# Four transformer blocks in one program: in the second attention a fill moves behind the turning of the maxima, and the next group's query moves from fills 2 and 3 to fills 4 and 5

## The chip, the cores and the metric

The kernel runs on one core of a Trainium2 chip. The metric is the device time of one execution in microseconds. Before the change three runs took 1568.33, 1568.34 and 1569.67 us; their median is 1568.34 us. Every matrix, vector and activation instruction runs on its own engine: TensorE (PE in the profile), VectorE (DVE), ScalarE (ACT) and GpSimd (POOL); transfers are issued by SyncE (SP).

## The reference

Sixteen batch elements of `x` (100 rows of 256) pass through four blocks one after the other, each of which also attends to a context `ctx` (361 rows of 256 per element). Cut to what matters, with `mha` standing for attention with softmax and an output projection:

```python
# block 0: 16 heads of 16
x = ln1(x + mha(x, x, x, causal=True))          # stage s0
x = ln2(x + mha(x, ctx, ctx, causal=False))     # stage c0, the second attention
x = ln3(x + gelu(x @ W1 + b1) @ W2 + b2)        # f0
# block 1: 4 heads of 64
x = x + mha(x, x, x);   x = x + swiglu(x)       # s1, f1
x = x + mha(x, ctx, ctx); x = x + swiglu(x)     # c1, f2
# block 2: 8 heads of 32, RMS norms, a gated recurrence over the 100 rows beside the attention
x = x + h_seq + mha(q, ctx, ctx) + 0.1 * v;  x = x + ffn(rms(x))   # c2, ft
# block 3
a = softmax(x @ ctx.T) @ ctx;  x = tanh(concat(x, a) @ W + b) + x
```

Each `ln` is a layer norm over the 256 features: subtract the mean, divide by the root of the variance, then gain and bias.

## The kernel before

The residual stream is held transposed, features on partitions, in two chunks of 128. Batch elements are taken one by one inside an attention stage; projections of the residual stream (queries, output projection, layer norm) are done for a group of four elements at a time, 400 columns. So c0 has 16 elements in 4 groups.

For one element of c0 the steps are these. Eight score tiles in bf16 (tokens T0 to T7) are made only for the row maxima, which VectorE reduces. The 128 maxima columns are turned by one small transpose on TensorE (token X), and VectorE copies them into rows, negated (`max_rows`). Six rounds of scores in fp32 (R0 to R5) have the maxima added by a small matmul, ScalarE takes the exponential into `probs`, and two products (P0, P1; P0 of an element is the token p0) multiply them with the values and sum the denominators. V0 to V2 make the values of the next element and K0, K1 the keys of the element after the next. The tokens n0 and n1 are the normalising on VectorE.

The order of the work is written out by hand: `ORDER["c0"]` (line 146) is a string of tokens, and all engines walk through the same string for each element (`pe_attention`, `act_attention`, `dve_attention`). Each engine takes from a token the part that is its own: for X, TensorE has the transpose and VectorE the copy, while ScalarE has nothing. TensorE works ahead: in the element b the tokens T, X and V are those of b + 1, K those of b + 2.

The token F is a fill. It takes the next piece of the work of a group out of generators (`pe_fill`, `act_fill`, `dve_fill`), which run in step on the three engines. There are three F per element, so twelve per group. Two things lie in them. One is the end of the group before (`pe_post`, `pe_chain` and their counterparts): output projection and layer norm. The other is the query of the next group (`pe_pre`, `act_pre`), two halves of 128 features, which starts `PRE_AT["c0"]` fills late and takes one half per fill; the last group has no next query in this stage. Before the change the fills of a group of c0 are, counted from 1:

| fill | TensorE | VectorE | ScalarE |
|---|---|---|---|
| 1 | output half 0 | add it to the residual | |
| 2 | output half 1, query half 0 | add it to the residual | drain query half 0 |
| 3 | query half 1 | sum of the two halves | drain query half 1 |
| 4 | mean product | centring, two operations | |
| 5 | | | squares, two operations |
| 6 | | sum of the squares | |
| 7 | variance product | | root |
| 8 | | reciprocal and scaling | |
| 9 | | | gain and bias |
| 10 to 12 | | | |

Fills 3, 6, 9 and 12 are those that stand last in an element, beside X.

Results in PSUM: the wide tiles (T, R, K) take pairs of banks out of three pairs in turn. All else (V, projections, mean, variance, the turning, the values' product P0) takes banks 6 and 7 in turn (`lin["c0"]`, class `Ring`). A use waits until the bank's last use, two before it in this order, was drained: V and the query halves by ScalarE, the output halves, the mean and the turning by VectorE, the variance by ScalarE's root, and the values' product by the normalising.

The queries go to `pool_masks` on GpSimd, which makes two masked copies per element, up to three elements ahead of their use by the score tiles.

Of the kernel before, what the change touches and what calls it, by code (L numbers as in the profile page):

```python
# [118 lines left out]
for a in ATT.values():  # L119
# [23 lines left out]

ORDER = {
# [5 lines left out]
}  # L150
POST_AT = {"s0": 3, "c0": 0, "s1": 2, "c1": 0, "c2": 6}
PRE_AT = {"s0": 11, "c0": 1, "s1": 4, "c1": 3, "c2": 1}
NORM_OF = {"s0": "n1", "c0": "n2"}
AFTER = {"f0": "c0", "f1": "s1", "f2": "c1"}
FINAL = ("c2", B - 1)
# [44 lines left out]
def build(nc, book, x_in, ctx_in, vec_in, const_in, src_in, w0_in, w1_in, w2_in, tw_in, out, spill):  # L200
    known = book.known
    with ExitStack() as ctx:
# [466 lines left out]
        def later(slots, part):  # L669
            for _ in range(slots):  # L670
                yield
            yield from part
# [59 lines left out]
        def pe_pre(pe, t, g):  # L732
            for which in ("q", "k") if ATT[t]["self"] else ("q",):
                for m in range(DC):
                    if t == "c2":
                        yield from pe_query(pe, t, g, m, which)
                    else:
                        for _ in pe_query(pe, t, g, m, which):
                            pass
                        yield  # L740
# [12 lines left out]
        def pe_fill(pe, t, g):  # L753
# [10 lines left out]
            if g + 1 < NG:  # L764
                parts.append(later(PRE_AT[t], pe_pre(pe, t, g + 1)))
            elif t == "s0":
# [473 lines left out]
        def act_pre(act, t, g):  # L1240
            for which in ("q", "k") if ATT[t]["self"] else ("q",):
                for m in range(DC):
                    if t == "c2":
                        yield
                    act_query(act, t, g, m, which)
                    yield
# [11 lines left out]
        def act_fill(act, t, g):  # L1258
# [11 lines left out]
            if g + 1 < NG:  # L1270
                parts.append(later(PRE_AT[t], act_pre(act, t, g + 1)))
            elif t == "s0":
# [1008 lines left out]
```

## Time and profile before

| what | number |
|---|---|
| profiled execution, device time | 1566.5 us |
| its span, first to last instruction | 1564.8 us |
| median of three runs | 1568.34 us |
| TensorE matmul busy | 1476.2 us (94%) |
| VectorE busy | 787.8 us (50%) |
| ScalarE busy | 668.4 us (43%) |
| GpSimd busy | 263.6 us (17%) |
| mean granted clock of TensorE | 0.987 |

A stage is read by its own part of the timeline: c0 runs from about 191 to 445 us. A line of the timeline has the start, the duration, the engine, the line of the program and the operation with what it writes and reads, how many instructions of the kind are merged in it, and in brackets the idle time of the engine before it with what ended it. Matmuls overlap in their pipeline, so the time that a product holds TensorE is read from its start to the start of the next one and not from its duration. The lines of the program that matter: L443 are projections and mean or variance products (told apart by what they read: `q_then_o` the output projection, `x_resid` the query, `t` the mean and variance, `ctx_t` the values V), L493 the keys K, L528 the score tiles T, L559 the turning X, L585 and L589 the rounds R, L629 the product with the values. On VectorE L1515 are the maxima, L1526 the copy of the turned maxima, L1584 the residual, L1619 the centring, L1630 and L1637 the two sums. On ScalarE L1097 drains a query half into `q_then_o`, L1175 takes exponentials, L1125 and L1129 copy the keys twice, L1146 the values, L1190 squares.

### The profile page before, as it was taken

To read this page: it belongs to the slowest core of one execution; us is meant where nothing else is said; L and a number is where in the kernel's file an instruction comes from. 1 tells how busy PE (TensorE), PEld (TensorE's weight loads), DVE (VectorE), ACT (ScalarE), POOL (GpSimd) and SP (SyncE) were. 2 spreads that over 40 slices of the span, in tenths; PEclk is the share of its full clock that TensorE was granted. 3 is DMA by queue.
4 is the path that set the end of the run, shared out by engine and by line. 5 is a ranking of instruction groups with operands and counts; after the bars stand their busy time and mean duration, and the time that the engine had idled before them with its cause. 6 is when DMAs were issued, how large, how long until landed. Compare 5 with 4: busy or idle time off the path is not lost.

```text
span 1564.8 us, 28689 instructions
## 1 busy us (share of the span) xinstructions
PE 1476.2 (94%) x12202; PEld 947.2 (61%) x12202; DVE 787.8 (50%) x1599; ACT 668.4 (43%) x1401; POOL 263.6 (17%) x443
## 2 busy tenths in 40 slices
PE   9888899898989999999999999999899999989998
PEld 8555565555555556555677765554566666655576
DVE  1677777867724266211233332324677777752132
ACT  2565556656545343111244432225544444443343
POOL 1433301010000000000022220000244544510000
PEclk9999999999989999999999999999899999999999
DMA  4311000000000020000200000000000000020032
GB/s 161 104 53 46 11 28 2 2 1 2 2 28 1 0 82 1 21 0 0 81 1 1 1 1 27 0 1 7 27 2 2 2 2 2 2 80 0 1 96 61
DMA packets 19562, 36.85 MB, mean 24 GB/s; under 512 B 2058, under 2 KB 17386, under 8 KB 18282
## 3 DMA queue, kind: packets, MB, share of 16 engines
q1 hardware_dynamic: 19434, 35.01, 6.7%
q8 instruction: 96, 1.57, 0.4%
q14 instruction: 32, 0.26, 0.1%
HBM read 33.36 MB, written 1.64 MB: 22 GB/s over the span
## 4 chain that ended last, share of the span: by engine, by line
PE 84%; DVE 9%; ACT 6%; issue 1%; DVEq 0%; ACTq 0%
PE psum L443 38%; PE psum L835 11%; PE psum L493 8%; PE psum L589 6%; PE psum L629 5%; ACT probs L1175 3%; DVE maxima L1515 3%; PE psum L585 3%; PE psum L528 2%; PE psum L940 2%; PE psum L968 1%; DVE t L1643 1%; PE psum L949 1%; PE psum L933 1%; PE psum L981 1%
## 5 line engine op out<-in xcount | busy, mean ns | idle before, releaser
L1515 DVE TENSOR_REDUCE maxima<-psum 100x2 f32<-100x722 f32 (+3 forms) x332 | 245.5, 760 | 109.7 <-PE psum L528 92.9
L443 PE MATMUL psum<-x_resid,weights 128*128 128x400 f32 x832 | 293.4, 503 | 3.7 <-ACT probs L1175 1.7
L443 PEld LDWEIGHTS psum<-x_resid,weights 128*128 128x128 f32 x832 | 156.5, 191 | 121.3 <-issue 3.8
L1175 ACT ACTIVATE probs<-psum 128x800 f32<-128x800 f32 (+3 forms) x224 | 168.0, 787 | 100.1 <-PE psum L589 99.4
L835 PE MATMUL psum<-weights 128*128 128x400 f32 x512 | 174.8, 499 | 0.7 <-DVE maxima L1515 0.7
L443 PE MATMUL psum<-weights,ctx_t 128*128 128x256 f32 (+1 forms) x576 | 155.6, 394 | 1.3 <-DVE max_rows L1526 0.7
L835 PEld LDWEIGHTS psum<-weights 128*128 128x128 f32 x512 | 97.2, 190 | 75.1 <-DVE maxima L1515 0.8
L493 PE MATMUL psum<-ctx_t,weights 128*128 128x361 f32 x384 | 137.5, 483 | 2.1 <-DVE weights L1770 0.8
L1097 ACT ACTIVATE weights<-psum 128x400 f32<-128x400 f32 (+2 forms) x80 | 37.9, 475 | 205.5 <-PE psum L443 205.4
L443 PEld LDWEIGHTS psum<-weights,ctx_t 128*128 128x128 f32 (+1 forms) x576 | 99.1, 184 | 41.3 <-issue 9.1
L629 PE MATMUL psum<-probs,values 128*32 128x100 f32 (+5 forms) x3328 | 113.1, 255 | 2.7 <-ACT q_then_o L1097 1.8
L1146 ACT ACTIVATE values<-psum 128x256 f32<-128x256 f32 (+2 forms) x176 | 67.7, 385 | 110.4 <-PE psum L443 75.3
L1999 POOL TENSOR_TENSOR q_masked_bf<-q_then_o,ones 128x200 bf16<-128x200 f32 x48 | 25.2, 528 | 504.8 <-ACT q_then_o L1097 442.6
L1770 DVE TENSOR_TENSOR weights<-psum,weights 128x400 f32<-128x400 f32 x64 | 36.8, 575 | 134.2 <-PE psum L443 117.9
L629 PEld LDWEIGHTS psum<-probs,values 128*32 128x32 f32 (+5 forms) x3328 | 86.2, 115 | 25.2 <-issue 19.9
L589 PE MATMUL psum<-q_masked,keys 32*128 32x200 f32 (+4 forms) x1408 | 97.8, 335 | 0.0
L493 PEld LDWEIGHTS psum<-ctx_t,weights 128*128 128x128 f32 x384 | 70.2, 194 | 35.1 <-issue 6.7
L1097 ACT ACTIVATE weights<-psum,vectors 128x400 f32<-128x400 f32 x80 | 45.9, 592 | 93.8 <-PE psum L443 92.6
L589 PEld LDWEIGHTS psum<-q_masked,keys 32*128 32x128 f32 (+4 forms) x1408 | 80.4, 181 | 0.2
L528 PE MATMUL psum<-keys_bf,q_masked_bf 32*100 32x361 bf16 (+1 forms) x448 | 68.9, 349 | 9.8 <-ACT probs L1175 6.2
L1526 DVE TENSOR_TENSOR max_rows<-psum,constants 128x400 bf16<-128x400 f32 (+1 forms) x80 | 39.0, 488 | 75.8 <-PE psum L559 75.2
L585 PE MATMUL psum<-max_rows,ones_bf 32*128 32x400 bf16 (+5 forms) x448 | 55.5, 345 | 18.5 <-DVE maxima L1515 11.3
(163 smaller groups left out, 2117.1 us busy)
## 6 DMA issues: line engine op xcount, KB each, us to landing
weights<-in_w SPq DMA_DIRECT2D x2, 3072.0 KB, 10.3
staged<-in_ctx SPq DMA_DIRECT2D x32, 128.0 KB, 2.1
values<-in_ctx SPq DMA_DIRECT2D x32, 128.0 KB, 2.2
weights<-in_w SPq DMA_DIRECT2D x3, 1024.0 KB, 5.1
weights<-in_src SPq DMA_DIRECT2D x1, 2368.0 KB, 13.4
weights<-in_w SPq DMA_DIRECT2D x1, 2048.0 KB, 8.0
weights<-in_tw SPq DMA_DIRECT2D x2, 1024.0 KB, 5.2
staged<-in_ctx SPq DMA_DIRECT2D x16, 105.0 KB, 2.1
```

Source lines behind the costliest of these rows:

```text
L443: i = nc.tensor.matmul(PS[0:rows, bk, 0:n], lhs, rhs, start=k == 0, stop=k == len(terms) - 1)
L493: i = nc.tensor.matmul(PS[:, bk + m, 0:C], w(WN[t][1], c, m * P, (m + 1) * P), CT[:, b, c, :], start=c == 0, stop=c == DC - 1)
L528: i = nc.tensor.matmul(PS[0:S, bk + d, 0:C], queries_bf(t, b, i0 + d, c, e), keys_bf(t, b, i0 + d, c, e), start=True, stop=True)
L585: nc.tensor.matmul(PS[0:kn, bk, 0:len(of) * n], ONEB[rows, 0:kn], maxima.unsqueeze(2).broadcast_to([a["tile"], c1 - c0, chunks, n]), start ...
L589: i = nc.tensor.matmul(PS[0:kn, bk, m * n:(m + 1) * n], keys_of(t, b, i0 + d, c, a["keys"][kc][0], kn), queries_of(t, b, i0 + d, c), start ...
L629: mm = nc.tensor.matmul(PS[head_rows(t, i, e), bk, o:o + S], lhs, probs_of(t, b, i, c, kc, kn, e), start=kc == 0, stop=kc == lastk)
L835: i = nc.tensor.matmul(PS[:, bk, 0:N], w(wd, k, m * P, (m + 1) * P), hidden[:, k, :], start=k == 0, stop=k == 7)
L1097: nc.scalar.activation(out, PS[0:rows, bank(use), 0:n], func, **kw).then_inc(act_results, mark("act", point or f"{use} out"))
L1146: nc.scalar.activation(dst, src, ACT.Copy).then_inc(act_results, mark("act", f"{use} out"))
L1175: nc.scalar.activation(PT[0:kn, k % PROBS_KEPT, :, 0:n], PS[0:kn, bk:bk + 2, 0:n], ACT.Exp).then_inc(act_results, mark("act", f"{t} p{b} { ...
L1515: nc.vector.reduce_max(top, src, AX).then_inc(dve_results, mark("dve", f"{t} m{b} {j}"))
L1526: nc.vector.tensor_tensor(MB[:, b % 2, 0:n * S].rearrange("p (s q) -> p s q", s=n), PS[:, bank(f"{t} mt{b}"), 0:S].unsqueeze(1).broadcast_ ...
```

## The change

Two entries are edited. In the string of c0 the last F and X change places, so the 3rd, 6th, 9th and 12th fill of a group stand behind X. The next group's query starts three fills late in place of one, so its halves are in fills 4 and 5, in the element after the one that had them in fills 2 and 3. Nothing is computed otherwise.

```diff
-    "c0": "T0 T1 T2 n0 P1 n1 R0 R1 V0 R2 R3 T3 V1 T4 R4 R5 T5 F T6 T7 F K0 V2 K1 F X p0",
+    "c0": "T0 T1 T2 n0 P1 n1 R0 R1 V0 R2 R3 T3 V1 T4 R4 R5 T5 F T6 T7 F K0 V2 K1 X F p0",
...
-PRE_AT = {"s0": 11, "c0": 1, "s1": 4, "c1": 3, "c2": 1}
+PRE_AT = {"s0": 11, "c0": 3, "s1": 4, "c1": 3, "c2": 1}
```

## Rows read from the trace of the kernel before

**Rows 1.** The page, chain that ended last: share of the span by engine.
```profile
PE 84%; DVE 9%; ACT 6%; issue 1%; DVEq 0%; ACTq 0%
```

**Rows 2.** Busy us by stretch between turnings: length, PE, PEld, DVE, ACT, POOL, clock, DMA, GB/s.
```profile
191.39:209.19 17.80, 16.71 (x146) 10.25 (x145) 11.88 (x18) 9.89 (x18) 1.66 (x2) 1.00 0.17 60
...
319.05:337.82 18.77, 18.03 (x210) 11.48 (x209) 11.88 (x18) 9.90 (x18) 1.66 (x2) 1.00 0.01 2
337.82:353.23 15.41, 13.76 (x197) 8.94 (x195) 11.62 (x18) 8.88 (x16) 1.66 (x2) 1.00 0.01 1
...
383.30:399.38 16.08, 15.34 (x202) 9.97 (x201) 11.88 (x18) 8.29 (x15) 1.66 (x2) 1.00 0.00 1
399.38:414.12 14.74, 13.69 (x196) 8.94 (x195) 11.62 (x18) 9.31 (x17) 0.00 (x0) 1.00 0.01 3
```

**Rows 3.** Timeline, TensorE and ScalarE, end of the ninth element (third group's first).
```profile
330.10 0.36 PE L528 MATMUL psum<-keys_bf,q_masked_bf 32*100 32x361 bf16 x4
...
330.39 1.61 PE L443 MATMUL psum<-q_then_o,weights 128*128 128x400 f32 x4
...
331.84 1.51 PE L443 MATMUL psum<-x_resid,weights 128*128 128x400 f32 x4
...
336.48 1.51 PE L443 MATMUL psum<-x_resid,weights 128*128 128x400 f32 x4
...
337.82 0.25 PE L559 MATMUL psum<-constants,maxima 100*128 100x100 f32 x1
338.02 0.59 ACT L1097 ACTIVATE q_then_o<-psum,vectors 128x400 f32<-128x400 f32 x1 [0.33 <-PE psum L443]
...
338.67 1.24 PE L629 MATMUL psum<-probs,values 128*32 128x100 f32 x48 [0.60 <-ACT q_then_o L1097]
```

**Rows 4.** Waits of TensorE, 191 to 427 us: us in total, times, longest.
```profile
PE psum L585 <- DVE maxima L1515: 10.2, 14, 1.3
...
PE psum L629 <- ACT q_then_o L1097: 1.8, 3, 0.6
```

**Rows 5.** Timeline, three engines, middle of the tenth element.
```profile
348.00 0.94 PE L443 MATMUL psum<-t,ones_mean 128*128 128x400 f32 x2
...
348.87 0.36 PE L528 MATMUL psum<-keys_bf,q_masked_bf 32*100 32x361 bf16 x2
...
348.98 1.05 DVE L1619 TENSOR_TENSOR t<-t,psum 128x400 f32<-128x400 f32 x2
349.54 0.35 PE L528 MATMUL psum<-keys_bf,q_masked_bf 32*100 32x361 bf16 x2 [0.32 <-ACT probs L1175]
349.58 1.02 ACT L1190 ACTIVATE t<-t 128x400 f32<-128x400 f32 x2
349.83 1.48 PE L493 MATMUL psum<-ctx_t,weights 128*128 128x361 f32 x4
...
351.35 0.57 ACT L1125 ACTIVATE keys_bf<-psum,vectors 128x361 bf16<-128x361 f32 x1 [0.75 <-PE psum L493]
```

**Rows 6.** Timeline, TensorE and VectorE, end of the thirteenth element (no next query).
```profile
397.37 0.58 DVE L1630 TENSOR_TENSOR t<-t 128x400 f32<-128x400 f32 x1
...
399.38 0.25 PE L559 MATMUL psum<-constants,maxima 100*128 100x100 f32 x1
399.56 1.25 PE L629 MATMUL psum<-probs,values 128*32 128x100 f32 x48
...
399.67 0.57 DVE L1526 TENSOR_TENSOR max_rows<-psum,constants 128x400 bf16<-128x400 f32 x1 [1.72 <-PE psum L559]
...
401.14 2.54 DVE L1515 TENSOR_REDUCE maxima<-psum 100x2 f32<-100x722 f32 x3 [0.89 <-PE psum L528]
```

**Rows 7.** Timeline: masks of the next group's first element, and the tiles that read them.
```profile
348.10 0.85 POOL L2004 TENSOR_TENSOR q_masked_bf<-q_then_o,constants 128x400 bf16<-128x400 f32 x1 [17.84 <-PE psum L528]
...
369.32 0.51 PE L528 MATMUL psum<-keys_bf,q_masked_bf 32*100 32x361 bf16 x6
```

**Rows 8.** Busy time by stretches behind the stage; columns as in rows 2.
```profile
433.00:443.00 10.00, 7.45 (x91) 5.41 (x92) 2.25 (x5) 5.32 (x7) 0.00 (x0) 0.50 0.01 2
```

## The prediction

> **What bounds the kernel now.** I read the chain of work that ended last first: TensorE carries 84% of it [rows 1], so an edit is worth the time by which TensorE comes to the end of its list sooner. The list is fixed in the code and TensorE works it off in order; what counts in the second attention (c0) is therefore its own matmul time and its waits. Second, the busy time by stretches, cut at the turnings of the maxima, one stretch per batch element [rows 2]. The reader is to see two lengths there. The element in which the two query products are issued (319.05, the ninth) takes 18.77 us and the element after it 15.41. In the last group, where no next query exists, the same two places take 16.08 and 14.74. So a group with a query costs 18.77 + 15.41 - 16.08 - 14.74 = 3.36 us more than one without, though everything else in the two elements is alike. Third, the timeline of TensorE and of its neighbours in these elements [rows 3, 5, 6], to see of what the 3.36 us are made.
>
> They are two things. 2.69 us (18.77 - 16.08) are the two products themselves: the second one holds TensorE from 336.48 to 337.82, 1.34 us, and nothing of that lies beside a wait [rows 3]. The other 0.67 us is a wait that the second product causes one step later. The general banks 6 and 7 are taken in turn, so each use waits for the drain of the use two before it. In the query's element the order is second query half, turning, probabilities times values; that last product needs the bank of the query half, which ScalarE drains only from 338.02 on, because it has the keys' two copies ahead of it. The turning starts at 337.82 and the values at 338.67, 0.85 us later, with the idle time put to q_then_o on ScalarE [rows 3]. In the last group the same step takes 399.56 - 399.38 = 0.18 us [rows 6]. The difference is the 0.67 us, and it is all of 15.41 - 14.74 too. The view of waits lists this wait three times in the stage [rows 4]: once for each group that has a next query.
>
> **The change part by part.** Nothing is added or removed; things move.
>
> The swap of F and X in the string. On TensorE the fills that stand there are the 3rd, 6th, 9th and 12th of a group; once the query has left the 3rd, all four issue nothing on TensorE. ScalarE's fills do not cross anything, since X is no work of ScalarE. Only VectorE's list changes: the sum of the two halves (3rd fill) and the sum of the squares (6th) go behind the copying of the turned maxima. In the last group the first of these stands at 397.37 before the change, and VectorE then idles until the turned maxima come at 399.67; they end at 400.24; it idles 0.89 us again until the next score tile comes at 401.14 [rows 6]. The sum takes 0.58 us, so behind the copy it fits in the 0.89 us with 0.31 left. Its readers (the mean product, the variance product) come an element later. Cost taken: 0. If that cover were gone, 0.58 us in each of 8 elements (two fills in four groups), 4.6 us: the rival below.
>
> The query out of fills 2 and 3. The element becomes what the last group's is: 18.77 goes to 16.08, -2.69 us. The wait behind the turning goes too: the use two before the values is then the element's last V product, whose drain is over in time in the last group, as the 0.18 us show [rows 6]. That takes 0.67 us off the next element. The turning itself now takes the bank of the second output half, drained on VectorE before the sum at 397.37 and needed at 399.38 [rows 6]: 2 us to spare.
>
> The query into fills 4 and 5 of the next element. Before the change: mean product 348.00, score pair T6 at 348.87, pair T7 at 349.54, first key product K0 at 349.83 [rows 5]. T7 is late because its banks wait for ScalarE's exponentials (idle 0.32). Where nothing is waited for, T6 and T7 together take 330.39 - 330.10 = 0.29 us [rows 3]; here T6 to K0 takes 0.96. So 0.67 us of TensorE's time is free. The first query half goes between mean and T6 and moves T6 to 350.21, past the exponentials; T7 follows at once; the second half goes before K0. From mean to K0: 0.87 + 1.34 + 0.29 + 1.34 = 3.84 us in place of 1.83, which is +2.01.
>
> What must hold for that. The second half starts at 350.50 in the bank of the mean, which VectorE's centring gives back: 348.98 + 1.05 = 350.03 [rows 5], 0.47 us to spare. ScalarE: a drain starts about 1.54 us after its product (336.48 to 338.02, rows 3) and takes 0.59; so the first half is drained 350.41 to 351.00, the squares (1.02 us) go to 352.02, the second half is drained 352.04 to 352.63. The keys' copy behind them came at 351.35 after 0.75 us of idle [rows 5], 1.52 us after K0; now it is due at 351.84 + 1.52 = 353.36. So ScalarE's queue stays ahead by 0.7 us. The banks of V2 and of the turning, which now wait for these two drains, are asked for after 353. GpSimd's masks of the next group's first element start at 348.10 and wait from now on for the second drain, until 352.63; two of 0.85 us end by 354.4, and the score tiles that read them come at 369.32 [rows 7]. SyncE has no transfer that waits for a query.
>
> A place that no row shows is a query half straight behind the mean or behind T7. Its bounds are from both sides: at the dearest neither half hides anything and each costs the 1.45 us that an output half straight behind score tiles took (330.39 to 331.84, rows 3), 2.90; at the cheapest the whole 0.67 is hidden, 2.01, and no less, since TensorE has no other wait between mean and turning. I take 2.01, by the rows of this very element.
>
> The sum. Per group: -2.69 - 0.67 + 2.01 = -1.35 us. Three groups issue a next query; the first of them has its element at 17.80 us instead of 18.77 [rows 2] because it starts behind another stage, with the same two products and the same wait after them [rows 4]. 3 x 1.35 = 4.05 us; with the dearest placement 3 x 0.46 = 1.4 us. The profiled execution took 1566.5 us (span 1564.8), so it would take 1562.4. It lies 1.8 us under the median of the runs, 1568.34, on which the forecast stands: 1568.34 - 4.05 = **1564.3**.
>
> **A rule weighed.** The rows show a stretch at half the granted clock just behind this stage: 433 to 443 us at 0.50 (the level of 1.2 GHz), with TensorE busy 7.45 us of the 10 [rows 8]. The Trainium skill, "TensorE: Matmul & The Clock Gate", section "What's actually happening", says that the clock is gated by recent activity in a window that runs free and is not reset by the kernel. By that rule, work that comes 4 us sooner meets the window at another point, and the stretch can begin or end elsewhere in the work; by the rows alone it stays where it is. Whether it moves is no term of the sum, but it is a rival.
>
> **The rivals.**
> (a) The queries cost their full price in the new place and only the wait goes: 3 x 0.67 = 2.0 us, 1566.3; at the dearest 1566.9. For it: 0.47 us to spare in the mean's bank is little, and a late centring would hold the second half. Against: the T7 wait is in the trace of every element with a mean. It would read as no change.
> (b) The low clock behind the stage moves. If the 10 us stretch does not come, its 7.45 busy us take half, -3.7: 1560.6. If it lasts twice as long, or comes once more elsewhere, +3.7: 1568.0. For it: the runs of one kernel differ by 1.3 us and the profiled one by more. Against: the change touches nothing behind the tenth element, 60 us ahead of that stretch.
> (c) The other side: the sum behind the turning. VectorE's maxima already hold the first scores of each element (the wait put to maxima is the largest of TensorE in this stage, rows 4). If copy and sum together last longer than the score tile takes to come, each of 8 elements is late by up to 0.58 us: +4.6 against -4.05, **1568.9**, slower than before. It decides when the copy's end plus the sum passes the 0.89 us of idle; the rows leave 0.31, so I think little of it.
> (d) The change does not do what it says: the moved F issues nothing on TensorE, so the swap alone is worth nothing and all of the effect is the query's. This is part of the forecast, not a time of its own.
>
> **How the numbers follow.** Forecast 0.66 (own range 1562.6 to 1566.0), (a) 0.15, (b) 0.13 in equal halves, (c) 0.06. The range 1561.2 to 1567.4 holds the forecast, (a) and half of (b) and leaves the far ends of (b) and (c). A measurement of this kernel can tell about 0.2%, 3.1 us, from no change; faster means under 1565.2. Of the forecast's 0.66 some 0.56 lies below that, with 0.06 of (b): 0.62. Slower means above 1571.5, which only several ends together reach: 0.05. The rest, 0.33, is no change.
>
> **What would show it.** Right: the stretches between turnings of elements 1, 5 and 9 at 16.1 us (15.1 in the first), those after them at 16.75, no wait on q_then_o before the values, T7 without idle time. Wrong: an idle time before the second query half put to VectorE's centring (a), the next element's first maxima without idle time before them and a longer wait of the scores on maxima (c), a granted clock of 0.50 that lasts longer or not at all (b).

## The result and the profile after

The changed kernel takes 1563.49 us in the median of 20 runs against 1568.86 us of the kernel before in 20; the ratio is 0.9966, 95% interval 0.9956 to 0.9975. By the ratio that is 5.3 us less (3.9 to 6.9), where 4.05 was forecast. The profiled execution took 1565.87 us, span 1564.1.

The stretches between turnings are read first, as in [rows 2]: length of the stretch, then the engines' busy time, clock, transfers. Of the changed kernel, first and second element, then ninth and tenth, thirteenth and fourteenth:

```profile
192.43:207.66 15.23, 14.34 (x139) 8.74 (x137) 11.30 (x17) 8.30 (x15) 1.67 (x2) 0.97 0.14 43
207.66:224.42 16.76, 16.02 (x205) 10.35 (x203) 11.72 (x18) 10.34 (x19) 1.66 (x2) 1.00 0.07 26
319.23:335.32 16.09, 15.35 (x202) 9.97 (x201) 11.31 (x17) 8.30 (x15) 1.67 (x2) 1.00 0.01 2
335.32:352.08 16.76, 16.02 (x204) 10.35 (x203) 11.72 (x18) 10.34 (x19) 1.66 (x2) 1.00 0.00 1
382.15:398.25 16.10, 15.36 (x203) 9.97 (x201) 11.31 (x17) 8.30 (x15) 1.66 (x2) 1.00 0.00 1
398.25:412.99 14.74, 13.69 (x197) 8.94 (x195) 11.63 (x18) 9.32 (x17) 0.00 (x0) 1.00 0.01 3
```

The reader is to see 16.09 and 16.76, where 18.77 and 15.41 stood: together 32.85 in place of 34.18, 1.33 us less per group. The last group, which issues no query, kept its lengths. The first element's 15.23 has a clock of 0.97 in it; in a second profile of the changed kernel, at full clock, it is 15.11.

The timeline of the tenth element, where the queries are now, answers to [rows 5]; TensorE, ScalarE, GpSimd and VectorE's centring:

```profile
344.84 0.94 PE L443 MATMUL psum<-t,ones_mean 128*128 128x400 f32 x2
...
345.61 1.51 PE L443 MATMUL psum<-x_resid,weights 128*128 128x400 f32 x4
345.81 1.05 DVE L1619 TENSOR_TENSOR t<-t,psum 128x400 f32<-128x400 f32 x2
...
347.05 0.36 PE L528 MATMUL psum<-keys_bf,q_masked_bf 32*100 32x361 bf16 x4
347.16 0.59 ACT L1097 ACTIVATE q_then_o<-psum,vectors 128x400 f32<-128x400 f32 x1 [0.83 <-PE psum L443]
347.34 1.61 PE L443 MATMUL psum<-x_resid,weights 128*128 128x400 f32 x4
...
348.79 1.38 PE L493 MATMUL psum<-ctx_t,weights 128*128 128x361 f32 x4
348.99 0.59 ACT L1097 ACTIVATE q_then_o<-psum,vectors 128x400 f32<-128x400 f32 x1 [0.39 <-PE psum L443]
349.66 0.85 POOL L2004 TENSOR_TENSOR q_masked_bf<-q_then_o,constants 128x400 bf16<-128x400 f32 x1 [19.23 <-ACT q_then_o L1097]
```

T6 and T7 stand as one row of four, without idle time before them: the wait for the exponentials is filled. At the end of the ninth element the values follow the turning after 0.18 us (335.32 and 335.50), and VectorE does copy, sum and maxima in the new order, with 0.41 us still idle, which answers to [rows 3, 6]:

```profile
335.50 1.24 PE L629 MATMUL psum<-probs,values 128*32 128x100 f32 x48
...
335.61 0.57 DVE L1526 TENSOR_TENSOR max_rows<-psum,constants 128x400 bf16<-128x400 f32 x1 [2.40 <-PE psum L559]
...
336.10 0.56 DVE L1630 TENSOR_TENSOR t<-t 128x400 f32<-128x400 f32 x1
...
337.07 2.54 DVE L1515 TENSOR_REDUCE maxima<-psum 100x2 f32<-100x722 f32 x3 [0.41 <-PE psum L528]
```

TensorE's waits in the stage, as in [rows 4]: the row with q_then_o is gone, the wait for exponentials is 4.6 us where it was 5.6, and the wait for maxima is what it was. The row of the kernel before, then two of the changed kernel:

```profile
PE psum L528 <- ACT probs L1175: 5.6, 13, 0.7
```
```profile
PE psum L585 <- DVE maxima L1515: 10.3, 15, 1.3
PE psum L528 <- ACT probs L1175: 4.6, 10, 0.7
```

One thing in this execution is not the change's, as further profiles show below. The fourth element took 17.16 us, with 3.4 us of it at half clock; the stretch behind the stage [rows 8] is here from 432 to 439. Busy time by stretches:

```profile
239.16:256.32 17.16, 14.58 (x195) 9.46 (x193) 12.09 (x18) 11.03 (x18) 1.66 (x2) 0.90 0.00 1
251.50:254.90 3.40, 3.40 (x8) 1.92 (x8) 0.84 (x2) 1.02 (x2) 0.00 (x0) 0.50 0.00 0
432.00:439.20 7.20, 4.79 (x68) 3.69 (x72) 2.11 (x4) 4.60 (x7) 0.00 (x0) 0.53 0.00 0
```

### The profile page after: what moved, and what is told of

Its sections match the earlier page's. It is cut to its first block, busy times and chain, and to the rows that moved or that the text cites. A ratio compares the mean times of both kernels' runs of the same rounds, so it can differ in the third digit from the quotient of the medians.

```text
span 1564.1 us, 28695 instructions
## 1 busy us (share of the span) xinstructions
PE 1479.5 (95%) x12202; PEld 949.1 (61%) x12202; DVE 787.6 (50%) x1599; ACT 669.1 (43%) x1401; POOL 263.6 (17%) x443
## 3 DMA queue, kind: packets, MB, share of 16 engines
HBM read 33.36 MB, written 1.64 MB: 22 GB/s over the span
## 4 chain that ended last, share of the span: by engine, by line
PE 84%; DVE 8%; ACT 6%; issue 1%; DMA 0%; SPq 0%; DVEq 0%; ACTq 0%
PE psum L443 38%; PE psum L835 11%; PE psum L493 8%; PE psum L589 6%; PE psum L629 5%; ACT probs L1175 3%; PE psum L585 3%; DVE maxima L1515 3%; PE psum L528 2%; PE psum L940 2%; PE psum L968 1%; DVE t L1643 1%; PE psum L949 1%; PE psum L933 1%; PE psum L981 1%
```

## The experiments

Intervals of ratios are at 95% and against the kernel before. Each kernel was also profiled, and the lengths between turnings repeat from one execution to the next within 0.03 us where the clock is full; so they decide where the run times, which spread over up to 10 us within one kernel, can't.

**The swap alone.** In the kernel before:

```diff
-F T6 T7 F K0 V2 K1 F X p0
+F T6 T7 F K0 V2 K1 X F p0
```

> Only F and X change places; the query stays in fills 2 and 3, so its second half is now issued behind the turning. Theory (3.36 us per group = 2.69 us of products that lie beside no wait + 0.67 us of wait for the drain of the second half): the values' product now waits for the turned maxima, which are copied while the second half runs, so the 0.67 us go and the products cost as before. Stretches between turnings of the ninth and tenth element 17.43 and 16.08 (sum 33.51 against 34.18 before and 32.85 after), three groups: -2.0 us against before, about 1566.8. Rival (the swap is worth nothing and all comes from where the query lies): sum 34.18, 0 us.

Measured: ratio 0.9976 (0.9962 to 0.9989). Ninth and tenth element:

```profile
319.65:337.09 17.44, 16.70 (x207) 10.73 (x206) 11.30 (x17) 8.88 (x16) 1.66 (x2) 1.00 0.01 2
337.09:353.19 16.10, 15.05 (x200) 9.62 (x199) 11.62 (x18) 9.90 (x18) 1.66 (x2) 1.00 0.00 1
```

33.54 against 34.18: the wait went and the two products kept their price. The rival falls. So the swap by itself is worth 0.64 us a group as long as the query is in the third fill; once the query has left it, nothing (the run without the swap, below).

**The third fill ahead of K1, in all elements.** In the kernel before:

```diff
-F T6 T7 F K0 V2 K1 F X p0
+F T6 T7 F K0 V2 F K1 X p0
```

> The kernel before with the third fill put between V2 and K1, so ScalarE drains the second query half ahead of the last keys. Nothing else is changed. Theory: only the wait of the values goes, 0.67 us in each of three groups: ninth element 18.77, tenth 14.74, -2.0 us against before. Rival (the wait is taken over by another one, such as the turning waiting for maxima or the next key pair for a drain): tenth element stays at 15.41 or the ninth grows, 0 us.

Measured: slower, 1.0036 (1.0026 to 1.0045). The first three elements of the group came out as the theory says, the fourth did not; ninth to twelfth:

```profile
325.03:343.80 18.77, 18.03 (x210) 11.49 (x209) 11.88 (x18) 9.49 (x17) 1.67 (x2) 1.00 0.01 2
343.80:358.54 14.74, 13.69 (x196) 8.94 (x195) 11.62 (x18) 9.31 (x17) 1.66 (x2) 1.00 0.01 1
358.54:373.29 14.75, 13.69 (x197) 8.94 (x195) 12.03 (x16) 10.13 (x17) 1.66 (x2) 1.00 0.01 3
373.29:390.77 17.48, 13.06 (x194) 8.70 (x193) 12.23 (x18) 10.79 (x18) 1.66 (x2) 1.00 0.01 2
```

The timeline at the start of the twelfth shows why:

```profile
374.78 1.33 ACT L1203 ACTIVATE x_resid<-t,vectors 128x400 f32<-128x400 f32 x2 [2.09 <-DVE t L1648]
...
377.06 0.35 PE L528 MATMUL psum<-keys_bf,q_masked_bf 32*100 32x361 bf16 x2 [2.06 <-ACT keys L1129]
```

A fill is moved for all elements, and the ninth fill holds the layer norm's gain and bias on ScalarE, which waits for VectorE's scaling. Ahead of K1's copies it holds these back, and the third score pair waits 2.06 us for their banks. The wait of 0.67 was indeed gone (14.74), and a larger one stood elsewhere: the rival, by a mechanism that neither had named. Two of the other groups' fourth elements had half clock besides (19.42 and 18.46).

**The same, in the first element of a group alone.**

```diff
+    if t == "c0" and b % GB == 0:
+        k = pieces.index(("K", 1))
+        pieces[k:k + 2] = [("F", 0), ("K", 1)]
```

> The kernel before, with the third fill ahead of K1 in the first element of each group alone, so the gain and bias of the layer norm (fill 9) stay behind the keys. Theory: only the wait for the second half's drain goes, since K1's product now lies between the half and the turning: ninth element 18.77, tenth 14.74, eleventh and twelfth 14.74 and 15.33 as before; -2.0 us by the stretches. Rival (the place of the fill ahead of K1 is itself dear, as in the run that moved it in all elements): the twelfth or first elements grow again, no gain.

Measured: 0.9980 (0.9970 to 0.9990), 3.1 us faster by the ratio. Ninth to twelfth element 18.78, 14.74, 14.73 and 15.33; the second of them, and the stage from first to last turning:

```profile
339.40:354.14 14.74, 13.68 (x197) 8.94 (x195) 11.62 (x18) 9.31 (x17) 1.66 (x2) 1.00 0.01 1
194.30:428.09 233.79, 214.28 (x2899) 139.28 (x2897) 175.67 (x258) 146.05 (x254) 21.62 (x26) 1.00 0.02 6
```

233.79 us against 235.80 in the kernel before (below): -2.0 us. The wait is worth 0.67 us a group by itself, as the prediction has it.

**The query one fill later.** In the changed kernel:

```diff
-PRE_AT = {"s0": 11, "c0": 3, ...
+PRE_AT = {"s0": 11, "c0": 4, ...
```

> The changed kernel with the query one fill later still, in fills 5 and 6: behind the score pair T7 and behind the turning, where TensorE waits for nothing. Theory (0.67 us of a group's gain is the wait of T7 for the exponentials, filled by the first half): the wait comes back, ninth, tenth and eleventh element 16.08, 16.08, 16.08 (48.24 against 47.58 after and 48.92 before); +2.0 us against the changed kernel, -2.0 against before. Rival (any place out of the crowded first element gains the same): 47.58, no difference to the changed kernel.

Measured: 0.9975 (0.9963 to 0.9986). T7 waits for the exponentials again, and ninth to eleventh element are 16.1 us each:

```profile
345.94 0.35 PE L528 MATMUL psum<-keys_bf,q_masked_bf 32*100 32x361 bf16 x2 [0.32 <-ACT probs L1175]
346.22 1.61 PE L443 MATMUL psum<-x_resid,weights 128*128 128x400 f32 x4
```
```profile
318.79:334.88 16.09, 15.35 (x202) 9.97 (x201) 11.30 (x17) 8.29 (x15) 1.66 (x2) 1.00 0.01 2
334.88:350.96 16.08, 15.03 (x200) 9.70 (x199) 11.63 (x18) 9.91 (x18) 0.00 (x0) 1.00 0.00 1
350.96:367.07 16.11, 15.05 (x200) 9.62 (x199) 12.50 (x17) 10.72 (x18) 3.33 (x4) 1.00 0.01 3
```

48.28 against 47.59 in the changed kernel: it is the wait of T7 that hides half a product, not the emptier element. The rival falls.

**The query moved without the swap.** In the kernel before:

```diff
-PRE_AT = {"s0": 11, "c0": 1, ...
+PRE_AT = {"s0": 11, "c0": 3, ...
```

> The query in fills 4 and 5 as in the changed kernel, but F ahead of X as before. Theory (the moved fill issues nothing on TensorE, and VectorE has the time for its sum on either side of the turning): stretches as in the changed kernel, 16.08 and 16.76; the same time, -4.05 us against before. Rival (the place of VectorE's sum matters): a longer wait of VectorE's or TensorE's beside the turning, some tenths of a us per element, up to 8 x 0.58 = 4.6 us between the two.

Measured: 0.9964 (0.9950 to 0.9978). Ninth and tenth element 16.09 and 16.76, the stage 231.79 us, the same as in the changed kernel (below). VectorE's sum costs nothing on either side.

**The two halves in two elements.** In the changed kernel, for c0, two empty fills between the halves, in both `pe_pre` and `act_pre`:

```diff
+                    if t == "c0" and m == 0:
+                        yield
+                        yield
```

> The changed kernel with the second query half three fills later, in fill 7 beside the variance product, where the score pair T7 waits for the exponentials as it does in fill 4. Theory (a half costs only what the 0.67 us of T7's wait does not hide): tenth and eleventh element 15.41 each, where 16.76 and 14.74 stood; the turned maxima then come after VectorE's scaling, so the twelfth falls from 15.33 to 14.74. Per group 61.6 us against 62.9, three groups: -3.8 us against the changed kernel, about 1559.7. Rival (ScalarE is full in the eleventh element, with the root's table load ahead of the drain of the half): the keys' copies are late there and the eleventh or twelfth element grows; 0 or up to +2.

Measured: 0.9974 (0.9965 to 0.9983), not faster than the changed kernel. Tenth and eleventh 15.42 and 15.42 as expected, but the eighth 15.64 and not 14.74, above even the 15.33 of the changed kernel (the twelfth, 17.32, had half clock). In the first group the third element takes 16.09: its variance product is of two parts (1.45 us in place of 0.77) and lies in the same fill as the half. The timeline around the turning that ends the seventh element:

```profile
299.25 1.73 DVE L1521 TENSOR_REDUCE maxima<-psum 100x2 f32<-100x722 f32 x2 [1.59 <-PE psum L528]
...
300.89 2.64 DVE L1649 RECIPROCAL t<-t 128x400 f32<-128x400 f32 x1
...
302.55 0.25 PE L559 MATMUL psum<-constants,maxima 100*128 100x100 f32 x1
...
304.73 0.56 DVE L1532 TENSOR_TENSOR max_rows<-psum,constants 128x400 bf16<-128x400 f32 x1
...
307.07 0.35 PE L585 MATMUL psum<-max_rows,ones_bf 32*128 32x400 bf16 x4 [1.49 <-DVE maxima L1521]
```

The half holds T6 and T7 back, and with them VectorE's maxima and, behind these, its reciprocal and scaling. So the turned maxima are copied 2.18 us behind the turning and the first scores wait 1.49 us. What was gained in one element came back in part in the next, through VectorE and not, as the rival had it, through ScalarE.

**The layer norm spread as well.** On top of it, variance, root, scaling and gain three fills later, on the three engines; on VectorE for instance:

```diff
-            for _ in range(2):
+            for _ in range(2 + more):
                 yield
             dve_scale(dve, n, g)
```

> As the split query, and variance, root, scaling and gain of the layer norm in c0 three fills later (10 to 12), so that each element has one product beside T7. Theory: first element of a group 16.67 (VectorE's scaling now ends in front of it), then 15.41, 14.74 (the second half fully hidden), 14.74 (the variance product fully hidden): 61.6 us per group, and no scaling and no table load ahead of the last two elements' scores, 1 to 2 us at the stage's end; -5 us against the changed kernel, about 1558.5. Rival (what is hidden in one element comes back in the next as VectorE's scaling behind the turning): 62.9 per group, no difference to the changed kernel.

Measured: 1555.24 us against 1569.14, ratio 0.9920 (0.9905 to 0.9936): faster than both kernels, since the changed one's interval against the same kernel begins at 0.9956. Ninth to twelfth element, and the stage:

```profile
313.26:329.94 16.68, 15.35 (x203) 9.97 (x201) 13.03 (x20) 10.92 (x18) 1.66 (x2) 1.00 0.01 2
329.94:345.36 15.42, 14.68 (x201) 9.58 (x199) 11.71 (x18) 9.74 (x18) 0.00 (x0) 1.00 0.01 1
345.36:360.10 14.74, 14.00 (x198) 9.21 (x197) 10.70 (x16) 8.90 (x16) 2.91 (x4) 1.00 0.01 3
360.10:374.84 14.74, 13.69 (x196) 8.94 (x195) 12.02 (x16) 10.12 (x17) 2.04 (x3) 1.00 0.01 2
191.52:418.77 227.25, 211.76 (x2897) 138.04 (x2895) 175.46 (x257) 143.67 (x252) 21.53 (x26) 1.00 0.02 6
```

The stage is 4.54 us shorter than in the changed kernel. Behind it, from its last turning to the first of the next attention stage, it takes 118.53 us (418.77 to 537.30), where both executions of the changed kernel that were profiled take 121.3 (426.04 to 547.33 and 424.90 to 546.18). So 2.8 us more come at the stage's end. Of these 1.64 us lie ahead of the first scores behind the last turning, 4.27 us after it in the changed kernel (426.04 to 430.31) and 2.63 us here (418.77 to 421.40); the changed kernel, then this one:

```profile
425.93 2.65 DVE L1643 RECIPROCAL t<-t 128x400 f32<-128x400 f32 x1 [0.43 <-ACT t L1196]
...
430.31 0.35 PE L585 MATMUL psum<-max_rows,ones_bf 32*128 32x400 bf16 x4 [1.78 <-DVE max_rows L1526]
```
```profile
421.40 0.35 PE L585 MATMUL psum<-max_rows,ones_bf 32*128 32x400 bf16 x4
```

In the changed kernel VectorE's reciprocal and scaling stand ahead of the copy of the turned maxima; here they come later, behind these scores (the variance product that they need starts at 426.39), and the wait is gone. The other 1.1 us come behind these scores, where the changed kernel has the half clock and this one has not; how much of them is the clock was not shown.

**Second profiles.** The kernel before and the changed one, unaltered, and the spread version.

> The kernel before, once more, for a second profile. Theory on the rest of the gain (all variants came out 1.5 to 1.9 us faster than their stretches add up to): the stretches at half clock lie elsewhere in each execution; this profile has the same lengths between turnings where the clock is full, and a half-clock stretch in another place, perhaps in the tenth element, which has TensorE's 0.60 us wait. Rival (half clock falls at the same places in every execution of a kernel): 433 to 443 us again.

> The changed kernel, once more, for a second profile: lengths between turnings 16.09 and 16.76 again. Theory (half clock lies elsewhere in each execution): the fourth element is back at 15.47, without the half clock that lengthened it to 17.16. Rival (the half clock at 251 us belongs to the changed order): 17.16 again.

> The version with the spread layer norm, once more, for a second profile. Theory (with no scaling ahead of the last scores TensorE pauses less at the stage's end, and the half clock behind the stage does not come): granted clock 1.00 from 415 to 470 us again, the part behind the last turning near 1132 us where the kernels before and after have 1135 to 1138. Rival (the one profile missed it by chance): a stretch at half clock near 425 to 440 us, 1135 us or more behind the last turning.

Stage c0 from first to last turning, kernel before and changed kernel, and the changed kernel's fourth element:

```profile
192.75:428.55 235.80, 214.49 (x2899) 139.29 (x2897) 175.69 (x258) 146.16 (x254) 21.65 (x26) 1.00 0.02 6
```
```profile
193.11:424.90 231.79, 213.23 (x2898) 138.95 (x2897) 175.57 (x258) 145.52 (x254) 21.63 (x26) 1.00 0.02 6
239.72:255.18 15.46, 12.88 (x194) 8.65 (x193) 12.09 (x18) 10.90 (x18) 1.66 (x2) 1.00 0.00 1
```

The stage is 4.01 us shorter, the half clock at 251 us did not come again, and in the kernel before no half clock fell on the tenth element. Behind the stage the kernel before had it from 435 to 442 and again from 479 to 483 us. The rival's 433 to 443 us did not come again; of the theory, the equal lengths held, and a half clock elsewhere came only 37 us behind the first one, not inside c0. The spread version had full clock from 415 to 470 us again, but took 1135.5 us behind the last turning, not 1132: half clock came for 10 us at 1111 us, where the first profile had 7 us of it at 1109, and for 3.4 us more at 1380. The first part of that expectation held, the second did not.

**Third and fourth profile of the kernel before**, since the runs gained 1.2 to 2 us more than the stretches:

> The kernel before, a third profile. The variants came out 1.2 to 2 us faster than their stretches in c0 add up to. Theory: in some executions of the kernel before a stretch at half clock falls inside c0 (each 3.4 us of it cost 1.70 us in the one execution of the changed kernel that had it), so c0 is longer than 235.8 us here or in the next run. Rival (c0 is always 235.8 us in the kernel before, and the rest is chance in the stages around it): 235.8.

> The kernel before, a fourth profile, for the same question: theory, a half-clock stretch inside c0 in one of the two and c0 longer than 235.8 us; rival, 235.8 us again.

The third has 235.81 us, the fourth 239.11. Two of its elements are longer by half clock: the fourth, 17.15 us, at the same place where the changed kernel had it once, and the twelfth, 16.98 in place of 15.33, at 381 us:

```profile
191.12:430.23 239.11, 217.81 (x2898) 141.06 (x2897) 175.66 (x258) 146.25 (x254) 21.63 (x26) 0.99 0.02 6
251.50:254.90 3.40, 3.40 (x8) 2.12 (x7) 0.74 (x1) 1.01 (x2) 0.00 (x0) 0.50 0.00 0
369.38:386.36 16.98, 14.53 (x195) 9.51 (x193) 11.95 (x18) 11.02 (x18) 1.66 (x2) 0.90 0.01 2
```

So half clock falls inside c0 in some executions of either kernel, with and without the change.

## Why the prediction was right, step by step

**The sum.** The ninth element fell by 2.68 us (2.69 forecast), the tenth rose by 1.35 (+2.01 - 0.67 = 1.34 forecast). Three groups: the stage 4.01 us shorter where 4.05 was forecast. The medians of the runs differ by 5.4 us, 1.3 more than forecast; 4.05 lies inside the interval (3.9 to 6.9), near its lower end. The forecast of 1564.3 us stood on 1568.34 before, while the 20 runs of the kernel before have 1568.86: that the time itself came out within 0.8 us, at 1563.49, owes something to luck.

**The wait behind the turning: right in size, wrong in its reason.** The prediction said that ScalarE drains the second half late because it has the keys' two copies ahead of it. [Rows 3] say otherwise: ScalarE was idle for 0.33 us before that drain and waited for the product itself. The drain came as soon as the product was done, and the values waited for it because only the small turning lay between the half and them. The run with K1 between half and turning has the wait removed and no other gain, which shows its size; it moves the drain ahead of the keys' copies as well, so against the prediction's reason it is the 0.33 us of idle that decides.

**The hidden half.** Mean and first half take 2.21 us together (344.84 to 347.05), as forecast, though as 0.77 and 1.44 and not as 0.87 and 1.34. The second half takes 1.45 behind the score pairs (347.34 to 348.79), not 1.34; the first key product behind it is shorter by the same 0.1 (348.79 to 350.01 against 349.83 to 351.15), so that small errors cancelled: in this the sum's 1.34 was lucky by 0.1 us. The run one fill later shows that it is T7's wait that hides 0.67.

**VectorE's sum, (c).** 0.41 us stay idle, 0.31 were forecast; the cover held, and the run without the swap shows the same stage time. The first group has no sum of the squares (L1637 comes three times in c0), so the moved sums are seven and not eight, and the rival's bound was 4.1 us and not 4.6.

**Query at full price, (a).** The second half started at 347.34; the mean's bank was free after the centring (345.81 + 1.05 = 346.86), 0.48 us sooner.

**That the swap does nothing, (d).** True only with the query gone from the third fill. By itself the swap removes the same wait, 0.64 us a group; the prediction did not say so.

**The clock, (b).** It does move, but in either kernel: behind the stage it lasted 10 us in two of the four profiles of the kernel before; in the other two, and in both of the changed kernel, it lasted 7 us and came for 3.4 us again near 478 us. Inside c0 it came in one of four profiles of the kernel before, twice, and in one of two of the changed one. By these profiles no gain or loss by it can be put down to the change.

What the 1.3 us beyond the stretches are stays open in part. The mean granted clock of a run is known for the 20 runs of the changed kernel, 0.9870, and for the 31 runs of the kernel before beside the first experiments, 0.9861. Lost clock is the span times what its mean is short of 1; the difference is 1.4 us of it. The five runs of the changed kernel at 0.990 and above take 1560.6 us in the mean and lose 14.7 us of clock, the four at 0.984 and below take 1567.7 us and lose 25.4: some 0.65 us of time per us lost. So, by an estimate from these numbers, 0.9 of the 1.3 us go with the clock. Whether the change brings it or chance does was not shown: single runs lie between 0.983 and 0.991, and of the variants whose c0 is shorter than before four have 0.9873 to 0.9880, the spread one 0.9918, but the one with the two halves in two elements 0.9854.

## What to carry to other kernels

Where banks are taken in turn, the place of a product decides not only what it costs but who waits for its drain two uses later: put a longer product between it and the next user. Fill a wait that recurs (here T7's for the exponentials) with one piece each time, and follow what the delayed tiles feed, since the next queue (VectorE's scaling) may give the gain back. A place in an order written by hand belongs to all that pass through it: moving a fill moved the ninth fill as well as the third.

## What the runs showed of the hardware that was not expected

One stretch of 3.4 us at half clock (0.50, the level of 1.2 GHz) cost 1.70 us inside c0 (17.16 against 15.46 for the same element of the changed kernel), and 1.68 and 1.65 us where the kernel before had two: half its length, with TensorE busy all through it (3.40 of 3.40 us). It recurred at 251.5 us in two kernels whose fourth elements begin within 0.1 us of each other (239.16 and 239.06), and stayed away in other executions of both.

By the rule that was weighed in the prediction, the Trainium skill, "TensorE: Matmul & The Clock Gate", section "What's actually happening", the half clock can meet other points of the same work in another execution. The traces agree for the fourth element, which had it in some executions of one kernel and not in others. Behind the stage they agree only in part: in all six profiles of the two kernels the stretch begins 5.6 to 6.5 us after the last turning, and it is its length that differs.

With the layer norm spread, TensorE did not fall to half clock behind the stage in either profile. In the changed kernel it had waited 1.78 us for the copy of the maxima before the fall (432.4 us), and was in a wait of 2.05 us for the exponentials when it came; in the spread version the first of these waits is gone and the second is 0.93 us. That the shorter waits keep the clock up was not tried by itself.
